# Attention, second norm and expert-weight casts of a fused transformer layer: projections one product per step, |q| on VectorE, six norm buffers, all casts ahead of the block loop

### What does this kernel compute?

```python
def layer(x):                                   # x: (4, 4096, 1024) float32
    x = x + attn(layernorm(x))
    return x + ffn(layernorm(x))

def attn(x, w_kv_down, w_kv_up, w_q, w_out):    # 16 heads of 64, KV rank 128, causal
    k, v = split((x @ w_kv_down) @ w_kv_up)
    q = x @ w_q
    att = softmax(causal(q @ k.T * 64 ** -0.5))
    return (att @ v) @ w_out

def ffn(x, ...):                                # 32 experts, top 6, inner 512; shared expert 1024
    shared_out = silu(x @ shared_gate_w.T) * (x @ shared_up_w.T) @ shared_down_w.T
    p = softmax(x @ router_weight.T)
    top = top_k(p + e_score_bias, 6); w = p[top] / sum(p[top])
    gate, up = split(x @ gate_up_proj[e].T)     # for the chosen experts e
    return sum_e w_e * (silu(gate) * up) @ down_proj[e].T + shared_out
```

### What does the change do?

Each projection unit is now one product, Q tasks have eight units, and K and V tasks alternate; 52 units are spread over the first 62 of 68 steps of a head pair, diagonal ones included, instead of 36 over the 48 full steps. |q| is made by VectorE from the evicted Q tiles instead of by ScalarE from PSUM (except for the first head pair). The second norm has six row buffers instead of three, evicts each transposed tile after the next tile's normalisation, and takes its statistics in batches of 4, 4, 4, 2 and 2 tiles. TensorE puts the first shared-expert product between the last norm tiles. All eight casts left over from attention are issued behind the output projection. The buffers of the router's tables move so that they fit beside six row buffers, and the one-hots wait for the stores of the rows.

```diff
-NPRE = 28
+LN_BATCH = [(0, 4), (4, 8), (8, 12), (12, 14), (14, 16)]
-TASKS = ([("K", j, 1) for j in range(8)] + [("V", j, 1) for j in range(8)]
-         + [("Q", 0, 4), ("Q", 1, 4), ("C", 0, 1), ("Q", 2, 4), ("C", 1, 1), ("Q", 3, 4), ("C", 2, 1), ("C", 3, 1)])
+TASKS = ([(kind, j, 1) for j in range(8) for kind in "KV"]
+         + [("Q", 0, 8), ("Q", 1, 8), ("C", 0, 1), ("Q", 2, 8), ("C", 1, 1), ("Q", 3, 8), ("C", 2, 1), ("C", 3, 1)])
@@ def _task_evictions(n)
     if n >= NTASK:
-        return (1, 1) if kind == "Q" else (1, 0)
+        return 1, 0
@@ CHUNKS
-        slots = [s for s, it in enumerate(ITS) if it["hp"] == hp and it["full"]]
+        slots = [s for s, it in enumerate(ITS) if it["hp"] == hp][:62]
@@ sync_program
-                          in_=xn3[:, (t % 3) * 1024:(t % 3 + 1) * 1024]).then_inc(xn_out[t % 3], 16)
+                          in_=xn6[:, (t % 6) * 1024:(t % 6 + 1) * 1024]).then_inc(xn_out[t % 6], 16)
@@ pe_program, project
-                for cc in (2 * c, 2 * c + 1):
-                    ins = TEN.matmul(bank, wq[:, cc * 1024 + hp * 128:cc * 1024 + (hp + 1) * 128],
-                                     xnT[:, cc * 2048 + j * 512:cc * 2048 + (j + 1) * 512],
-                                     start=(cc == 0), stop=(cc == 7))
+                ins = TEN.matmul(bank, wq[:, c * 1024 + hp * 128:c * 1024 + (hp + 1) * 128],
+                                 xnT[:, c * 2048 + j * 512:c * 2048 + (j + 1) * 512],
+                                 start=(c == 0), stop=(c == 7))
@@ pe_program, order behind attention
-        for t in range(16 + 7):
-            if t < 16:
-                outproj(t)
-            if 0 <= t - 6 < 16:
+        for t in range(16):
+            outproj(t)
+            if t >= 6:
                 norm_tp(t - 6)
-            if 0 <= t - 7 < 16:
+            if t >= 7:
                 router(t - 7)
...
+        for t in range(10, 14):
+            norm_tp(t)
+            router(t - 1)
+        shared_gu(0)
+        router(13)
+        norm_tp(14)
+        norm_tp(15)
+        router(14)
+        router(15)
@@ act_program
-        def abs_q(n):
-            j = TASKS[n % NTASK][1]
-            SCA.wait_ge(pj_v, NV[n + 1])
-            SCA.activation(out=absq[:, (j % 2) * 512:(j % 2 + 1) * 512],
-                           in_=pJ[:, (n % 2) * 512:(n % 2 + 1) * 512], func=AF.Abs, scale=0.125).then_inc(pj_a, 1)
...
-            for n in FINISHED[s - 1] if s >= 1 else []:
-                if TASKS[n % NTASK][0] == "Q":
-                    abs_q(n)
...
-            for t in range(4 * b, 4 * b + 4):
-                if t >= 3:
-                    SCA.wait_ge(ln_tp, t - 2)
-                    SCA.wait_ge(xn_out[t % 3], 16 * (t // 3))
...
-                SCA.wait_ge(ln_tp, t + 1)
-                SCA.activation(out=xn2T[:].rearrange("p (cc k) -> p cc k", cc=8)[:, :, t * 128:(t + 1) * 128],
...
+        for b, (t0, t1) in enumerate(LN_BATCH):
+            if b >= 1:
+                norm_evict(t0 - 1)
...
+            for t in range(t0, t1):
+                if t >= 6:
+                    SCA.wait_ge(ln_tp, t - 5)
+                    SCA.wait_ge(xn_out[t % 6], 16 * (t // 6))
...
+                if t > t0:
+                    norm_evict(t - 1)
+        norm_evict(15)
@@ dve_program, evict_task, kind Q
-                VEC.tensor_scalar(out=Q_A[p][0:64, c0:c1], in0=bank[0:64, :], scalar1=0.125, scalar2=None,
-                                  op0=ALU.mult).then_inc(pj_v, 1)
+                ins = VEC.tensor_scalar(out=Q_A[p][0:64, c0:c1], in0=bank[0:64, :], scalar1=0.125, scalar2=None,
+                                        op0=ALU.mult)
+                if first:
+                    ins.then_inc(pj_v, 1)
+                else:
+                    VEC.drain()
+                    a0 = (j % 2) * 512
+                    VEC.scalar_tensor_tensor(out=absq[0:64, a0:a0 + 512], in0=Q_A[p][0:64, c0:c1], scalar=-1.0,
+                                             in1=Q_A[p][0:64, c0:c1], op0=ALU.mult, op1=ALU.max)
+                    VEC.scalar_tensor_tensor(out=absq[64:128, a0:a0 + 512], in0=Q_B[p][64:128, c0:c1], scalar=-1.0,
+                                             in1=Q_B[p][64:128, c0:c1], op0=ALU.mult, op1=ALU.max
+                                             ).then_inc(pj_v, 1)
@@ dve_program, ahead of the one-hots
+        for g in range(6):
+            VEC.wait_ge(xn_out[g], 16 * (3 if g < 4 else 2))
@@ pool_program
-        for e in range(24, NPRE):
+        for e in range(24, 32):
             precast(e)
...
             if j < 32:
-                if NPRE <= j + 2 < 32:
-                    precast(j + 2)
-                else:
-                    cast_ready(j)
+                cast_ready(j)
```

More of the change, by code:

```diff
@@ L136, in build_nc @@
     xst = at("xst", 0, 16384, F32)
[L137 to L151, removed]
+    xn6 = at("xn6", 65536, 6144, BF16)
+    tA = at("tA", 77824, 512, F32)
+    tB = at("tB", 79872, 512, F32)
+    tC = at("tC", 81920, 512, F32)
+    tD = at("tD", 83968, 512, F32)
+    ohr = at("ohr", 65536, 2 * 768, BF16)
+    ohb = at("ohb", 68608, 2 * 1536, BF16)
+    tCmp = at("tCmp", 65536, 1024, F32)
+    slotf = at("slotf", 69632, 512, F32)
+    fbt = at("fbt", 74752, 128, F32)
+    relf = at("relf", 75264, 128, F32)
+    reli = at("reli", 75776, 128, I32)
+    rel3 = at("rel3", 76288, 128, I32)
+    rel3f = at("rel3f", 76800, 128, F32)
+    idxf = at("idxf", 77312, 128, F32)
     wgu = at("wgu", 86016, 16384, BF16)
@@ L229, in build_nc @@
     ln_tp, ln_xT = sem("ln_tp"), sem("ln_xT")
-    xn_out = [sem(f"xn_out{s}") for s in range(3)]
+    xn_out = [sem(f"xn_out{s}") for s in range(6)]
     r_logit, r_shift, r_exp, r_sel = sem("r_logit"), sem("r_shift"), sem("r_exp"), sem("r_sel")
@@ L487, in norm_tp @@
                 ins = TEN.transpose(pbt[:, (t % 2) * 1024 + cc * 128:(t % 2) * 1024 + (cc + 1) * 128],
-                                    xn3[:, (t % 3) * 1024 + cc * 128:(t % 3) * 1024 + (cc + 1) * 128], idn[:])
+                                    xn6[:, (t % 6) * 1024 + cc * 128:(t % 6) * 1024 + (cc + 1) * 128], idn[:])
             ins.then_inc(ln_tp, 1)
@@ L556, in row_list @@
             ins.then_inc(r_ohmm, 1)
+        for t in range(10, 14):
[7 more added lines that the diff above has]
+        router(15)
         for tb in range(4):
             for hc in range(8):
-                shared_gu(tb * 8 + hc)
+                if tb + hc > 0:
+                    shared_gu(tb * 8 + hc)
                 if tb == 1:
@@ L739, in act_program, with norm_evict @@
         SCA.preload_act_table(AF.Sqrt)
-        for b in range(4):
+        def norm_evict(t):
+            SCA.wait_ge(ln_tp, t + 1)
+            SCA.activation(out=xn2T[:].rearrange("p (cc k) -> p cc k", cc=8)[:, :, t * 128:(t + 1) * 128],
+                           in_=pbt[:, (t % 2) * 1024:(t % 2 + 1) * 1024].rearrange("p (cc k) -> p cc k", cc=8),
+                           func=AF.Copy).then_inc(ln_xT, 1)
+        for b, (t0, t1) in enumerate(LN_BATCH):
+            if b >= 1:
+                norm_evict(t0 - 1)
             SCA.wait_ge(ln_var, b + 1)
-            var4 = mv2[:].rearrange("p (t q) -> p t q", q=2)[:, 4 * b:4 * b + 4, 1]
-            SCA.activation(out=rst[:, 4 * b:4 * b + 4], in_=var4, func=AF.Sqrt,
-                           bias=eps[:, 0:1]).then_inc(ln_std, 1)
+            var = mv2[:].rearrange("p (t q) -> p t q", q=2)[:, t0:t1, 1]
+            SCA.activation(out=rst[:, t0:t1], in_=var, func=AF.Sqrt, bias=eps[:, 0:1]).then_inc(ln_std, 1)
             SCA.wait_ge(ln_rstd, b + 1)
-            for t in range(4 * b, 4 * b + 4):
-                if t >= 3:
-                    SCA.wait_ge(ln_tp, t - 2)
-                    SCA.wait_ge(xn_out[t % 3], 16 * (t // 3))
-                SCA.activation(out=xn3[:, (t % 3) * 1024:(t % 3 + 1) * 1024], in_=xst[:, t * 1024:(t + 1) * 1024],
+            for t in range(t0, t1):
+                if t >= 6:
+                    SCA.wait_ge(ln_tp, t - 5)
+                    SCA.wait_ge(xn_out[t % 6], 16 * (t // 6))
+                SCA.activation(out=xn6[:, (t % 6) * 1024:(t % 6 + 1) * 1024], in_=xst[:, t * 1024:(t + 1) * 1024],
                                func=AF.Identity, scale=rst[:, 16 + t:17 + t],
                                bias=rst[:, 32 + t:33 + t]).then_inc(ln_xn, 1)
-                SCA.wait_ge(ln_tp, t + 1)
-                SCA.activation(out=xn2T[:].rearrange("p (cc k) -> p cc k", cc=8)[:, :, t * 128:(t + 1) * 128],
-                               in_=pbt[:, (t % 2) * 1024:(t % 2 + 1) * 1024].rearrange("p (cc k) -> p cc k", cc=8),
-                               func=AF.Copy).then_inc(ln_xT, 1)
+                if t > t0:
+                    norm_evict(t - 1)
+        norm_evict(15)
         SCA.preload_act_table(AF.Exp)
@@ L931, in dve_program @@
                              in_=xst[:, t * 1024 + h * 512:t * 1024 + (h + 1) * 512])
-            if t % 4 == 3:
-                b = t // 4
+            for b, (t0, t1) in enumerate(LN_BATCH):
```

(16 more changed lines are left out.)

### What does the profiler show before the change?

One profiled execution on the slowest core, in us unless ns is written; L12 is line 12 of the kernel. 1 busy time (PEld: TensorE's weight loads), 2 busy tenths in 40 slices (PEclk: granted clock), 3 DMA queues, 4 the chain that ended last, 5 costly groups with the idle time before them and its releaser, 6 DMA issues.

```text
span 2371.8 us, 33019 instructions; the slowest of 8 cores (2352.5 to 2371.8 us)
## 1 busy us (share of the span) xinstructions
PE 1714.7 (72%) x9468; PEld 831.3 (35%) x9468; DVE 992.1 (42%) x1735; ACT 941.4 (40%) x1076; POOL 548.3 (23%) x565
## 2 busy tenths in 40 slices
PE   2668878787788888467898982199999999992000
PEld 1333333333333333333344541045554554551000
DVE  4753644636546325348722220023222232223566
ACT  3667877778778793310001220022222222220000
POOL 5000000000000000000004441044444445444542
PEclk8789999999999999779998995599999999996555
DMA  8899999999999381697215899989788888637998
GB/s 207 185 107 110 112 107 112 110 109 109 111 110 110 41 190 67 106 115 113 89 72 206 275 241 131 157 272 298 264 268 269 285 275 264 184 126 242 323 322 290
DMA packets 105841, 420.02 MB, mean 177 GB/s; under 512 B 39312, under 2 KB 39696, under 8 KB 94416
## 3 DMA queue, kind: packets, MB, share of 16 engines
q0 software_dynamic: 70544, 296.42, 67.0%
q1 hardware_dynamic: 35136, 121.48, 13.8%
HBM read 741.04 MB, written 188.22 MB: 392 GB/s over the span
## 4 chain that ended last, share of the span: by engine, by line
PE 51%; DVE 12%; DMA 12%; ACT 8%; issue 7%; another core or an unknown queue 4%; DVEq 2%; POOL 1%; ACTq 1%; SPq 0%; POOLq 0%
PE pbB L625 8%; PE pbB L631 8%; PE pbS L607 8%; ACT pT L729 6%; PE pbS L429 6%; PE pbB L444 5%; DMA cb<-ys,posu 5%; DMA xg<-xnrows,idxx 4%; PE pbt L588 3%; PE pbS L477 2%; PE pbt L397 2%; DVE cb L1183 2%; PE pbS L527 2%; PE pbS L517 2%
## 5 line engine op out<-in xcount | busy, mean ns | idle before, releaser
L729 ACT ACTIVATE pT<-pbS 128x1024 bf16<-128x1024 f32 x544 | 533.7, 1021 | 88.4 <-PE pbS L429 82.0
L444 PE MATMUL pbB<-pT,V 128*128 128x512 bf16 (+3 forms) x1280 | 340.0, 357 | 29.4 <-DVE pT L902 19.3
L772 ACT ACTIVATE ysb<-pbS 128x1024 f32<-128x1024 f32 x127 | 129.9, 1023 | 542.5 <-PE pbS L607 538.2
L1170 DVE TENSOR_TENSOR hmb<-pbB,hss 128x512 bf16<-128x512 f32 x127 | 87.9, 692 | 410.5 <-PE pbB L631 271.0
L625 PE MATMUL pbB<-wbytes,xT 128*128 x1016 | 242.1, 381 | 14.0 <-DVE xT L1162 11.5
L607 PE MATMUL pbS<-wbytes,hTb 128*128 x1016 | 248.1, 388 | 2.3 <-issue 1.4
L631 PE MATMUL pbB<-wbytes,xT 128*128 x1016 | 241.1, 380 | 0.0
L1260 POOL DMA_INDIRECT wbytes<-wdbf,idxw x127 | 125.4, 988 | 327.9 <-PE pbS L607 316.6
L1217 POOL DMA_DIRECT2D wgbf<-wallg x32 | 16.4, 512 | 794.1 <-DMA wdbf<-walld 737.2
L1252 POOL DMA_INDIRECT wbytes<-wgbf,idxw x127 | 125.9, 992 | 283.7 <-issue 152.6
L444 PEld LDWEIGHTS pbB<-pT,V 128*128 128x128 bf16 x1280 | 119.6, 100 | 148.6 <-issue 65.5
(11 more groups left out here) (192 smaller groups left out, 2183.8 us busy)
## 6 DMA issues: line engine op xcount, KB each, us to landing
wgbf<-wallg POOLq DMA_DIRECT2D x32, 2048.0 KB, 47.8
ys<-ysb SPq DMA_DIRECT2D x127, 512.0 KB
wdbf<-walld POOLq DMA_DIRECT2D x32, 1024.0 KB, 57.1
xs<-xp SPq DMA_DIRECT2D x32, 512.0 KB, 7.0
xst<-xp SPq DMA_DIRECT2D x16, 512.0 KB, 16.7
yout<-xst SPq DMA_DIRECT2D x16, 512.0 KB, 2.7
cb<-yout SPq DMA_DIRECT2D x16, 512.0 KB, 11.4
yout<-cb SPq DMA_DIRECT2D x16, 512.0 KB
```

What stands on the lines that cost most here:

```text
L444: ins = TEN.matmul(pY[:, h * 512 + q0:h * 512 + q0 + w], V_P[hp % 2][:, kt * 192 + h * 64:kt * 192 + h * 64 + 128], pT[:, (s % 4) * 1024 + ...
L729: SCA.activation(out=pT[:, (s % 4) * 1024:(s % 4 + 1) * 1024], in_=pS[:, (s % 2) * 1024:(s % 2 + 1) * 1024], func=AF.Exp).then_inc(e_done, 1)
L772: SCA.activation(out=ysb[:, (i % 2) * 1024:(i % 2 + 1) * 1024], in_=pbS[:, (i % 2) * 1024:(i % 2 + 1) * 1024], func=AF.Copy).then_inc(b_y, 1)
```

### How fast was the old version?

| | |
|---|---|
| median of 3 executions | 2396.84 us |
| lowest, highest | 2394.94, 2473.98 us |
| time of the profiled execution | 2372.82 us |
| its span, slowest core (1) | 2371.8 us |
| busy PE, DVE, ACT, POOL | 1714.7, 992.1, 941.4, 548.3 us |
| granted TensorE clock, core 1 | 0.888 of full speed |

### What was expected?

ScalarE's exponentials and TensorE's products were taken to pace the attention, TensorE the later blocks. Savings of 60 + 15 + 112 = 187 us off 2397 us gave 2210 us, 8 in 10 between 2160 and 2270 us.

### Did it help?

The kernel now needs 6.2% less time.

| | before | after |
|---|---|---|
| median | 2395.89 us | 2241.04 us |
| ratio of the times, 95% interval | 1 | 0.9375, 0.925 to 0.95 |
| span of the profiled execution, slowest core | 2371.8 us (core 1) | 2231.5 us (core 5) |
| busy PE, DVE, ACT, POOL | 1714.7, 992.1, 941.4, 548.3 us | 1696.1, 1028.0, 934.4, 546.1 us |
| granted TensorE clock, that core | 0.888 | 0.908 |

The kernel became 6.25% faster. The starts and ends of lines, taken from the traces of all eight cores, say where. Each entry is the median of the eight cores, in us from the start of the core's span; the last two columns are worked out from the others core by core.

The account below looks back on a forecast made before the run.

Parts of the forecast that it names:

- Blocks: First blocks of the expert loop: four casts stop TensorE for 118 us; moving them out saves about 112 us.
- Attention: Attention: taking |q| off ScalarE and splitting double products frees 75 us; scores take part back, 60 us saved.
- Seam: Stretch behind attention: the norm's store wait goes, about 30 us, but eight casts delay first gathers; about 15 us left.
- The strongest way to lose: VectorE starves TensorE in attention and eight casts hold early blocks, giving back all, near 2410 us; slower given 0.01.

### Why was the prediction right, and where its sum was not?

The main cause of the measured 155 us (2395.89 to 2241.04 us) is that no cast runs inside the block loop any more: the loop took 874.7 us before and 759.9 us after at the median of the eight cores. With nothing but four casts put back into it, the changed kernel took 2344.09 instead of 2241.04 us, its loop 876.5 us, and TensorE stopped again for 40.44, 23.66, 30.10 and 24.86 us. Four casts cost the loop 117 us, about what they take one behind the other at 28 to 31 us each. The cause is an order in GpSimd's program: it waits for an earlier cast to land before it issues the next one, or the gather of that expert, and the gathers behind it are not issued meanwhile. With the four casts put back it stood 100.7 us for them (core 1; 100.2 us in the kernel before), and in the stop from 1448 to 1477 us TensorE was busy for none of 29 us while the DMA engines had a share of 0.96. Casts in the loop that no gather stands behind were not run. There would be little room for them: from the loop's start to its first cast, 153 us, the share was already about 0.78, which leaves an estimated 34 us of the 117 that four casts need.

**Blocks: forecast 112 us saved, measured 114.8 us.** The step read the four stops in the chain of waits, 118 us together, and took them as gone. It was right in mechanism and size. In the time it is worth less when done alone, so that the gains of the three steps are no simple sum: the kernel before with only all eight casts moved out of the loop lost 110 us of loop at the median core, started the loop 20 us later, and became about 54 us faster, and two of its cores kept loops of 800 and 808 us. That spread between cores was not forecast and is not explained.

**Attention: forecast 60 us saved, measured 44.5 us.** The step took 75 us off ScalarE for |q| (0.6 us of work and 2.1 us of waiting, 28 times) and let a longer wait for scores take back 15. The mechanism was right; the term that was mis-sized is those 15 us. With |q| alone put back on ScalarE the output projection began 32.6 us later; the single products over 62 steps, with K and V tasks in turn, gave 10.2 us more. In 540 us of core 5, the 42.0 us that ScalarE waited for |q| and its 13.7 us of work went, but its wait for scores rose from 31.4 to 52.6 us. TensorE, which had waited 51.2 us for ScalarE's exponentials, now waited 7.8 us for them and 14.3 us for VectorE's |q|: behind the change ScalarE waits more for TensorE than TensorE for it. The spreading over diagonal steps also brought a wait that the step had not counted: TensorE's value products waited 33.8 us for VectorE's copy of the last sums (6.9 us before, 29.8 us with |q| on ScalarE; their wait for masks fell from 16.2 to 0.6 us), and ScalarE's logarithm 22.8 us for the same copy. What the attention would gain without that wait is not shown.

**Seam: forecast 15 us saved, measured 14.2 us lost.** This step failed, in its sign. Its first half, that six buffers and late eviction save 30 us of the norm, holds for the norm itself: from the first output product to the first shared-expert product it took 81 us after, 119 us before. Its second half, that the eight casts end only shortly before the loop, was also seen: casts were issued from 930 to 1124 us and the DMA share stayed at 1.00 until 1180 us (core 5), 250 us behind the first cast, as forecast. What it left out is what else waits on the same DMA engines:

- The one-hots lie where the row buffers were, so VectorE waits until every store of normalised rows has landed, and these were still under way among the casts: 38.4 us on core 5. The last product of the shared expert started 339.2 us behind the first output product, against 336.7 us before, so the whole gain of the norm was gone there.
- The loop's first buffers lie where the residual rows were, so the first gathers wait for their stores to land. The last stores landed 2.7 us after issue before, and 12.0 to 17.2 us after issue behind eight casts (core 5). From the last shared-expert product to the first gate product it took 24.5 us instead of 13.0 us. GpSimd's wait for these stores, 83.1 us against 69.1 us before, is new only in its last 14.0 us.

Each of the two hides what the other costs. With the one-hots moved to free memory, the last shared-expert product started 35 us earlier and the first gate product came at 1226.6 us instead of 1221.3 us, as the stores landed no sooner: the time stayed (ratio 0.9373 against 0.9375). In five kernels with eight casts behind the output projection, with the old norm or the new, with the one-hots' wait or without, the way from the first output product to the first gate product was 364 to 372 us. With four casts there and the one-hots' wait kept it was 353.7 us, and with four casts there and the one-hots in free memory 315.8 us, against 349.6 us before: only there does the norm's gain, 34 us, appear.

The three misses of the sum, 15.5 us too much in the attention, 29.2 in the seam and 2.8 too little in the loop, add up to 42 us; by the last gate product the kernel gained 145 us where 187 were forecast. 2241 us lies inside the range of 2160 to 2270 us because the largest term, the loop's, was read from four rows that were all of its loss, and because the range was wide enough to hold a seam with the wrong sign.

**The strongest way to lose** was, in the prediction, that VectorE would starve TensorE and the casts would hold the early blocks. Both parts were there in a small way (the waits for VectorE's copies and |q|, the later landing ahead of the loop), and neither came near the 187 us.

### What carries over to other kernels?

A long transfer that the issuing engine must see landed before it goes on does not belong into a loop whose gathers that engine issues: four stops of 118 us in the chain of waits were worth 115 us of loop here. But the stretch that takes the transfers in is no longer what it was. List every store and load whose landing releases a buffer there: stores that landed in 3 us took 84 us at the median. Then ask how much of such a wait is new, and which of several waits ends last, as a saving on the engines ahead of that one is worth nothing. Before work is moved from one engine to another that is half idle, look which of the other's instructions two engines wait for, and compare these waits before and after.

### What did the runs show of the hardware?

- A 512 KB store issued by SyncE landed after 2.7 us at the median before, twelve of the 16 being issued when the DMA engines had a share of 0.24, and after 83.7 us (12.0 to 174.4 us) beside and behind eight casts issued by GpSimd. The Trainium skill, "DMA: Bandwidth & Descriptors", section "Issuing engines are not separate DMA queues", says that transfers of different issuing engines run on the same 16 DMA engines and interleave; the trace agrees, with these numbers. The same page of the Trainium skill, section "Queues, rings and completion order", says that each DMA engine takes turns between its queues, a packet at a time. The turns gave the two sides no equal bytes here: the first four stores of core 5, issued from 987.2 to 1003.6 us, landed at about 1077, 1112, 1143 and 1178 us, which is an estimated 16 GB/s (512 KB in 34 us), while the stretch moved 118 GB/s in all and a cast was issued every 28 to 31 us, hardly later than during the attention (every 28 to 29 us).
- With twelve stores issued and nine of them not yet landed, SyncE's issue of the next one took 34.74 us on core 5 with the one-hots in free memory, where 0.33 us is usual. Why is not shown.
- |q| as product and maximum of a 64x512 bfloat16 tile in SBUF took VectorE 684 to 689 ns, as long as the eviction of a 64x512 float32 tile from PSUM (683 to 695 ns). The smaller type in SBUF bought nothing there.
- In the stretch from 1420 to 1480 us before, with TensorE busy for 15.96 of 60 us, its granted clock was 0.58; in the loop after, busy for 96 to 100 of 100 us, it was 0.98 to 1.00. So a stop also costs clock in the products behind it: with the casts back in the loop, eight down products took 2.98 us right behind the first stop and 3.40 to 3.41 us right behind the three others, at a granted clock of 0.50 to 0.60, and 1.73 us elsewhere at 1.00. A clock of 0.50 is the lower of the two levels, 1.2 GHz, against 2.4 GHz.
